# A four-layer graph network on one core: one value-product chunk, one weight load, one table load and one score row moved

## The chip, the cores and the metric

The kernel runs on one core of one Trainium2 chip. A core has five engines with queues of their own: TensorE (matmuls, here PE), VectorE (DVE), ScalarE (ACT), GpSimd (POOL) and SyncE (SP, which here only issues DMAs). They meet at semaphores alone. The metric is the device time of one execution in microseconds, as the median of several executions.

## What is computed

Four graph layers over 1250 nodes of 512 features and 20,000 edges, each followed by a residual addition and a layer norm. The change touches the first layer, an attention over the edges, and the fourth, which has four transformer blocks of four heads each:

```python
# layer 0
HW = h @ W;  s = HW @ a[:512, 0];  t = HW @ a[512:, 0]
e = leaky_relu(s[row] + t[col], 0.2)
att = segment_softmax(e, row)                 # over the edges of a node
agg = segment_sum(att[:, None] * h[col], row)
out = silu(agg) @ base_w.T + einsum('nip,oip->no', b_splines(agg), spline_w)
# layer 3, for each of 4 blocks
y = cond_layer_norm(x, cond, ...)
q, k, v = ((y @ w + b).reshape(N, 4, 128) for w, b in ...)     # q times 128 ** -0.5
attn = segment_softmax(sum(q[src] * k[dst]), src)
x = x + segment_sum(attn * v[dst], src).reshape(N, 512) @ wo + bo
y = cond_layer_norm(x, cond, ...)
x = x + relu(y @ m_w1 + m_b1) @ m_w2 + m_b2
```

## The kernel before

The edges are turned into a dense matrix of counts, 1250 by 1250. After that each attention is dense: a row tile of 125 nodes has its scores against all 1250 nodes, the logarithm of the count is added as a mask (a very negative number where there is no edge), and a softmax runs over the row. There are T = 10 row tiles. The semaphores and the order of every engine's work are written by hand; there is no scheduler.

**Counting (lines 1012 to 1034 and 1481 to 1507).** The edges are sorted by destination. WINDOWS = 50 windows of 25 destinations each are counted one after the other. For a window, VectorE makes pairs of one-hot tiles (`one_hot`, lines 1013 and 1014) and TensorE multiplies them into PSUM: one head product, then a loop of `extras` products whose number is data, then two more head products. Where a window begins and how many extras it has stands in a small table in SBUF, two windows to a 32-bit word. VectorE (line 1024) and TensorE (line 1494) each read it into registers, for LOADED = 10 windows (5 words) at a time, so five times each. VectorE may be two windows ahead of TensorE with head tiles, and one product ahead in the loop. After every second window TensorE also transposes a pair of windows (line 1478), and three times it does eight matmuls of the score row `t` (line 1471). ScalarE copies the results out (`item_taken` counts these copies) and takes the logarithm.

**First layer's attention (lines 1051 to 1077).** For row tile t, VectorE does `raw(t)`, which is two instructions: the raw score row (line 1055, from `t_row`, `t_row02` and the column `s08`) and the mask row (line 1056, from the logarithms). Then come `masked(t)` (line 1062, addition and row minimum) and, after ScalarE's exponential, `divide(t)`. All of it waits at line 1064 for the last of the 28 items, the last logarithms.

**Fourth layer's attention (line 1909 on for TensorE).** Block b, head h, n = 4b + h. For each row tile t: `scores(b, h, t)` writes 1250 scores into `psA` (three matmuls at line 1829, each listed twice in the trace, so x6). VectorE's `shift3` (line 1346) adds the mask and frees `psA`; ScalarE takes the exponential (906); VectorE the reciprocal (`recip3`, 1351); ScalarE multiplies by it (911); and VectorE's `turn3` (1358) transposes the row into `turned_p`. The product with the values of a head runs one head later on TensorE, in ten pieces, `chunk(n, c)` (1847, 16 matmuls each, in four PSUM strips). In the middle heads chunks come in pairs after odd row tiles; in the last head chunk t - 1 follows the scores of row tile t. Between them stand pieces of the next head's q and k projections (`piece`), of which the last head has none. When all ten chunks of a head are done, `take_strips` copies the four strips out, two on VectorE (1373) and two on ScalarE (917), and only then may the next head's first chunk start (`acc_taken`). `turned_p` is one buffer in two layouts by turns: row t of head n may be written only when chunk t of head n - 1 has been used (`chunk_used`). VectorE's order at each row tile is `shift3(i)`, `turn3(i - 1)`, `recip3(i)`, and in the first row tile of heads 2 and 3 also `take_strips(n - 2)`. ScalarE has its `take_strips(n - 2)` behind the first row's line 911.

**SyncE's queue in the attention (lines 585 to 610).** For each row tile it loads the mask of the row three ahead (lines 545 and 546, 610 KB, into one of three slots, as soon as `shift3` has freed the slot). In between it loads the values of heads (564) and the weights of what comes next: `wo` and `m_w1` at the last head's row 0, `m_w2` at its row 4, each 1 MB (486). They go into slots of WS that hold the q, k and v weights before. One wait in this queue holds all that stands behind it.

## Time and profile before

| | us |
|---|---|
| median of 3 runs | 2705.87 |
| lowest and highest | 2702.87, 2707.92 |
| the profiled execution | 2701.96 |
| its span, first to last instruction | 2700.1 |
| mean granted TensorE clock | 0.984 of full |

In the profiled execution counting lasts to 139 us, the first layer to about 600, the second and third to about 1060, and the four blocks from 1065, 1479, 1896 and 2308 on to the end. 1.9 us of the profiled time lie outside the span. A row of the timeline gives the start and duration of one or several equal instructions of an engine, and in brackets how long the engine was idle before and what released it. TensorE's matmuls overlap each other, so the time of a group of them is best read as the distance from its start to the start of the next group.

### The profile page before, as it was taken

What the parts mean: (1) busy time and instruction counts of PE and PEld (TensorE: products, weight loads), DVE (VectorE), ACT (ScalarE), POOL (GpSimd) and SP (SyncE); (2) the same over time, 40 slices, a digit from 0 to 9 for tenths busy, and PEclk for the clock granted to TensorE, in tenths of its full rate; (3) what the DMA queues carried; (4) which work ended last, traced back from release to release, by engine and by line L of the source; (5) the groups of instructions that cost most, each with busy time, mean ns of one, the idle gap of its engine ahead of it and who ended that gap; (6) DMA issues with size and microseconds to landing.
All of it is one profiled execution on the core that took longest, in us unless ns stands there. A gap on an engine that the chain in (4) does not pass through costs nothing.

```text
span 2700.1 us, 36818 instructions
## 1 busy us (share of the span) xinstructions
PE 2584.7 (96%) x14160; PEld 1514.4 (56%) x14160; DVE 1552.6 (58%) x2622; ACT 1112.8 (41%) x1492; POOL 114.4 (4%) x96
## 2 busy tenths in 40 slices
PE   7789999989999799999999999999999999999998
PEld 5575444459877444565644465644456644456654
DVE  6784857529999544555445555455455455355553
ACT  3344635328988512445321444311344411344511
POOL 0000000010000001000011000010100010100010
PEclk9989999988999899999999999999999999999999
DMA  4443111101112212567402566502566701566702
GB/s 133 143 151 120 62 63 62 65 20 38 55 38 76 66 36 76 164 142 175 91 18 69 154 153 162 122 18 64 135 147 149 166 18 39 145 151 140 186 1 76
DMA packets 168427, 262.45 MB, mean 97 GB/s; under 512 B 17080, under 2 KB 114958, under 8 KB 165825
## 3 DMA queue, kind: packets, MB, share of 16 engines
q1 hardware_dynamic: 167438, 258.98, 36.1%
q8 instruction: 114, 1.87, 0.3%
q10 hardware_dynamic: 816, 1.12, 0.1%
q14 instruction: 59, 0.48, 0.1%
HBM read 225.60 MB, written 34.44 MB: 96 GB/s over the span
## 4 chain that ended last, share of the span: by engine, by line
PE 86%; DVE 5%; issue 4%; ACT 2%; DMA 2%; DVEq 1%; SPq 0%; ACTq 0%
PE psA L1829 12%; PE psB L1877 7%; PE psC L1847 7%; PE psB L1847 5%; PE psD L1802 5%; PE psC L1802 5%; PE psB L1613 3%; PE psA L1613 3%; PE psC L1861 3%; PE psD L1861 3%; PE psC L1944 3%; PE psD L1944 2%; PE psC L1613 2%; PE psB L1661 2%; PE psD L1613 2%
## 5 line engine op out<-in xcount | busy, mean ns | idle before, releaser
L1847 PE MATMUL psC<-MP 32*128 32x320 f32 (+1 forms) x1280 | 370.9, 439 | 12.0 <-DVE MP L1358 6.6
L906 ACT ACTIVATE MP<-MP,cols 125x1250 f32<-125x1250 f32 x160 | 214.0, 1338 | 401.3 <-DVE cols L1346 401.3
L1847 PE MATMUL psD<-MP 32*128 32x320 f32 (+1 forms) x1280 | 371.0, 439 | 0.0
L1847 PE MATMUL psB<-MP 32*128 32x290 f32 (+3 forms) x2560 | 371.0, 428 | 0.0
L1847 PEld LDWEIGHTS psB<-MP 32*128 32x128 f32 (+1 forms) x2560 | 292.8, 186 | 11.6 <-issue 0.3
L1346 DVE CUSTOM_DVE_ANT_0 MP<-psA,OT 125x1250 f32<-125x1250 f32 x107 | 156.2, 1460 | 230.3 <-PE psA L1829 223.0
L1358 DVE STREAM_TRANSPOSE MP<-MP 128x1280 f32<-128x1280 f32 x160 | 241.4, 1509 | 64.9 <-PE psB L1847 64.9
L1847 PEld LDWEIGHTS psC<-MP 32*128 32x128 f32 (+1 forms) x1280 | 233.7, 187 | 58.6 <-issue 25.4
L911 ACT ACTIVATE MP<-MP,cols 125x1250 f32<-125x1250 f32 x160 | 214.0, 1338 | 94.3 <-DVE cols L1351 94.3
L1847 PEld LDWEIGHTS psD<-MP 32*128 32x128 f32 (+1 forms) x1280 | 233.7, 187 | 0.0
L1877 PE MATMUL psB<-XT,WS 128*128 128x512 f32 (+1 forms) x576 | 214.0, 514 | 0.0
L1829 PE MATMUL psA<-MP 128*125 128x512 f32 (+1 forms) x480 | 188.3, 527 | 11.6 <-DVE cols L1346 11.6
L1829 PE MATMUL psA<-QK 128*125 128x512 f32 (+1 forms) x480 | 183.5, 517 | 3.2 <-issue 2.4
L636 POOL TENSOR_TENSOR X<-X,bias 125x512 f32<-125x512 f32 x80 | 100.2, 1272 | 1924.5 <-DVE MP L1310 1201.2
L1877 PEld LDWEIGHTS psB<-XT,WS 128*128 128x128 f32 x576 | 108.2, 189 | 84.7 <-issue 84.2
L1829 PEld LDWEIGHTS psA<-MP 128*125 128x125 f32 x480 | 85.7, 188 | 123.9 <-issue 107.4
L885 ACT ACTIVATE cols<-moments,eps 125x1 f32<-125x1 f32 x90 | 26.5, 295 | 309.1 <-DVE moments L1293 309.1
L1829 PEld LDWEIGHTS psA<-QK 128*125 128x125 f32 x480 | 87.8, 187 | 112.1 <-issue 106.1
L1802 PE MATMUL psC<-WS,OT 128*125 128x512 f32 x320 | 144.6, 594 | 4.1 <-DVE OT L1373 4.1
L1802 PE MATMUL psD<-WS,OT 128*125 128x512 f32 x320 | 143.9, 592 | 0.0
L1346 DVE CUSTOM_DVE_ANT_0 MP<-psA,MP 125x1250 f32<-125x1250 f32 x53 | 77.4, 1460 | 108.8 <-PE psA L1829 106.7
L1303 DVE TENSOR_TENSOR X<-X,psC 125x512 f32<-125x512 f32 x40 | 27.5, 688 | 193.0 <-PE psC L1802 193.0
(329 smaller groups left out, 4429.4 us busy)
## 6 DMA issues: line engine op xcount, KB each, us to landing
OT<-mask_dram SPq DMA_DIRECT2D x107, 546.9 KB
MP<-mask_dram SPq DMA_DIRECT2D x53, 546.9 KB
MP<-value_dram SPq DMA_DIRECT2D x192, 128.0 KB, 4.2
MP<-in_spline_w SPq DMA_DIRECT2D x18, 1024.0 KB, 4.8
MP<-value_dram SPq DMA_DIRECT2D x64, 256.0 KB, 7.0
value_dram<-VH SPq DMA_DIRECT2D x40, 256.0 KB, 2.7
WS<-in_m_w SPq DMA_DIRECT2D x8, 1024.0 KB, 10.1
OT<-mask_dram SPq DMA_DIRECT2D x107, 63.5 KB
```

The source lines that it names most:

```text
L636: pool.tensor_tensor(X[0:TP, t, :], X[0:TP, t, :], bias3[0:TP, :], ALU.add).then_inc(bias3_added, 1)
L906: act.activation(p, p, ACT.Exp, bias=own(shift2, i), scale=-1.0, accum_out=own(den2, i)).then_inc(exped, 1)
L911: act.activation(p, p, ACT.Copy, scale=own(inv2, i)).then_inc(prob_ready, 1)
L1346: dve.tensor_tensor_reduce(strip_p[i % 2][0:TP, 0:N], psA[0:TP, 0:N], mask_slot[i % 3][0:TP, :], -1.0, NO_ROW, ALU.add, ALU.min, own(shift ...
L1358: dve.transpose(turned_at(n, t), strip_p[i % 2].rearrange("p (c x) -> p c x", x=128)).then_inc(turned, 1)
L1613: mm = pe.matmul(bank, basis[n % 3][:, c, TP * i:TP * (i + 1)], pslot[n % 3][:, c, :], start=(k == 0 and c == 0), stop=(k == NB - 1 and c ...
L1802: mm = pe.matmul(acc[t % 2][0:TP, :], tile_of(OT, f, t), w[:, f, :], start=(f == 0), stop=(f == FC - 1))
L1829: mm = pe.matmul(psA[0:TP, c0:c0 + w0], q[:, TP * t:TP * (t + 1)], k[:, c0:c0 + w0], start=True, stop=True)
L1847: mm = pe.matmul(strip_ps[a_][:, 0:T * w], values4[32 * a_:32 * a_ + rows, block, :], p_t[32 * a_:32 * a_ + rows, :, c, 32 * k:32 * k + w] ...
L1861: mm = pe.matmul(acc[t % 2][0:rows, :], XT[:, f, 128 * t:128 * t + rows], wslot[2][:, f, :], start=(f == 0), stop=(f == FC - 1))
L1877: mm = pe.matmul(piece_ps[:, 0:w0], wslot[s][:, f, DH * (h + 1):DH * (h + 2)], XT[:, f, c0:c0 + w0], start=(f == 0), stop=(f == FC - 1))
L1944: mm = pe.matmul(acc[k % 2][:, 0:w0], wslot[1][:, f, 128 * o:128 * (o + 1)], XT[:, f, c0:c0 + w0], start=(f == 0), stop=(f == FC - 1))
```

## The change

Four places are edited.

1. `LOADED` becomes WINDOWS: the whole table of 25 words is read in one load on each of the two engines.
2. `m_w2` is loaded at row 2 of the third head (h = 2), not at row 4 of the last.
3. The mask row is taken out of `raw(t)` into `mask_row(t)`. The first raw score row waits for item 12, the last piece of `t_row`, and the first mask row for item 28. The order of the other instructions on VectorE is the same.
4. Chunk 9 of the second head is not done in the third head's last row, but behind the last head's first score row.

```diff
--- before.py
+++ after.py
@@ -37,7 +37,7 @@
 PAIRS = WINDOWS // 2
 HEADS_W = 3
 PAD = 4
-LOADED = 10
+LOADED = WINDOWS
 ER = EC // 2
 KEY = 2048
 BIG = 1e30
@@ -604,7 +604,7 @@
                             weight(0, "wo", b)
                             sp.wait_ge(k_done, 3 * (n + 1))
                             weight(1, "m_w1", b)
-                        if h == HEADS - 1 and t == 4:
+                        if h == 2 and t == 2:
                             sp.wait_ge(v_ready, T * (b + 1))
                             weight(2, "m_w2", b)
                 values_load(b * HEADS + HEADS - 1, 3)
@@ -1053,6 +1053,8 @@
                 if t >= R:
                     dve.wait_ge(turned, t - R + 1)
                 dve.scalar_tensor_tensor(slot(t), t_row[0:TP, :], s08[0:TP, t:t + 1], t_row02[0:TP, :], ALU.add, ALU.max).then_inc(raw_ready, 1)
+
+            def mask_row(t):
                 dve.scalar_tensor_tensor(M[0:TP, t, :], log_c[0:TP, t, :], 1e28, log_c[0:TP, t, :], ALU.mult, ALU.min).then_inc(mask_ready, 1)
 
             def masked(t):
@@ -1061,19 +1063,24 @@
                 settle(dve)
                 dve.tensor_tensor_reduce(slot(t), slot(t), M[0:TP, t, :], -1.0, NO_ROW, ALU.add, ALU.min, own(shift2, t)).then_inc(shifted, 1)
 
-            dve.wait_ge(item_taken, PAIRS + len(COLS))
+            dve.wait_ge(item_taken, max(ROW_AT) + len(COLS))
             dve.wait_ge(s_in, 32)
             raw(0)
+            dve.wait_ge(item_taken, PAIRS + len(COLS))
+            mask_row(0)
             masked(0)
             raw(1)
+            mask_row(1)
             divide(0)
             masked(1)
             raw(2)
+            mask_row(2)
             masked(2)
             for t in range(1, T):
                 divide(t)
                 if t + 2 < T:
                     raw(t + 2)
+                    mask_row(t + 2)
                     masked(t + 2)
 
             def add_x1(t):
@@ -1910,11 +1917,14 @@
                     n = b * HEADS + h
                     for t in range(T):
                         scores(b, h, t)
-                        if h == HEADS - 1 and t:
+                        if h == HEADS - 1 and t == 0:
+                            chunk(n - 2, T - 1)
+                        elif h == HEADS - 1:
                             chunk(n - 1, t - 1)
                         elif h and t % 2:
                             chunk(n - 1, t - 1)
-                            chunk(n - 1, t)
+                            if h < HEADS - 2 or t < T - 1:
+                                chunk(n - 1, t)
                         if h == 0:
                             values(b, t)
                         piece(b, h, t)
```

TensorE where the last head of block 0 starts (L1829 are scores, L1847 are chunks; the last row of the chunk that is last in the third head comes first). Before:

```order
L1847 MATMUL psB<-MP 128x290
L1829 MATMUL psA<-MP 125x512 [waits shifted,k_done,q_done]
L1829 MATMUL psA<-MP 125x512
L1829 MATMUL psA<-MP 125x226
L1829 MATMUL psA<-MP 125x512 [waits shifted]
L1829 MATMUL psA<-MP 125x512
L1829 MATMUL psA<-MP 125x226
L1847 MATMUL psC<-MP 128x320 [waits v_done,values_in,acc_taken,turned]
```

And now, with scores at L1836 and chunks at L1854:

```order
L1854 MATMUL psB<-MP 128x290
L1836 MATMUL psA<-MP 125x512 [waits shifted,k_done,q_done]
L1836 MATMUL psA<-MP 125x512
L1836 MATMUL psA<-MP 125x226
L1854 MATMUL psC<-MP 128x320
L1854 MATMUL psD<-MP 128x320
L1854 MATMUL psB<-MP 128x320
L1854 MATMUL psB<-MP 128x290
...
L1836 MATMUL psA<-MP 125x512 [waits shifted]
L1836 MATMUL psA<-MP 125x512
L1836 MATMUL psA<-MP 125x226
L1854 MATMUL psC<-MP 128x320 [waits v_done,values_in,acc_taken,turned]
```

Two groups of scores stood next to each other; now the 16 matmuls of one chunk stand between them.

SyncE's queue in the third and last head of block 0 (in_m_w is an MLP weight). Before, rows 1 and 2 of the third head, and rows 4 and 5 of the last:

```order
L545 DMA OT<-mask_dram 112x1250 [waits m_in1,shifted]
L546 DMA OT<-mask_dram 13x1250
L545 DMA MP<-mask_dram 112x1250 [waits m_in2,shifted]
...
L486 DMA WS<-in_m_w 128x4x512 [waits v_ready]
L564 DMA MP<-value_dram 32x16x128 [waits values_in,chunk_used,value_out1,value_out0]
L564 DMA MP<-value_dram 32x16x128 x3
```

Now, rows 2 and 3 of the third head:

```order
L545 DMA OT<-mask_dram 112x1250 [waits m_in1,shifted]
L546 DMA OT<-mask_dram 13x1250
L486 DMA WS<-in_m_w 128x4x512 [waits v_ready]
L545 DMA MP<-mask_dram 112x1250 [waits m_in2,shifted]
L546 DMA MP<-mask_dram 13x1250
```

The weight went from ahead of the last head's large value load (4 DMAs of 256 KB) to between two masks of the third head.

VectorE where the first attention starts. Before:

```order
L1040 TENSOR_SCALAR att<-head_of_sb,cols 128x8 x7
L1055 SCALAR_TENSOR_TENSOR MP<-QK,cols 125x1250 [waits s_in,item_taken]
L1056 SCALAR_TENSOR_TENSOR MP<-MP 125x1250
L1062 ISA MP,cols<-MP 125x1250 [waits raw_ready,mask_ready]
L1062 ISA cols 125x1
```

Now (the mask row is L1058, the reduction L1064):

```order
L1040 TENSOR_SCALAR att<-head_of_sb,cols 128x8 x7
L1055 SCALAR_TENSOR_TENSOR MP<-QK,cols 125x1250 [waits s_in,item_taken]
L1058 SCALAR_TENSOR_TENSOR MP<-MP 125x1250 [waits item_taken]
L1064 ISA MP,cols<-MP 125x1250 [waits raw_ready,mask_ready]
L1064 ISA cols 125x1
```

The instructions are the same; the wait for the last item moved from the raw row to the mask row, and the raw row waits for an earlier item.

## Rows read from the trace of the kernel before

**Rows 1.** The page: the chain of waits that ended last, by engine.
```profile
PE 86%; DVE 5%; issue 4%; ACT 2%; DMA 2%; DVEq 1%; SPq 0%; ACTq 0%
```

**Rows 2.** The count-table loads: ns (minimum/median/maximum), first and last start.
```profile
L1024 DVEq TENSOR_LOAD <-WS x5: 593/1181/1931, 11.6 to 116.6; - x5
...
L1494 PEldq TENSOR_LOAD <-WS x5: 593/1248/1432, 14.1 to 117.4; - x5
```

**Rows 3.** Timeline, VectorE, counting: start, duration us, instruction, [idle before <- releaser].
```profile
40.01 0.29 DVE L1013 TENSOR_SCALAR OT<-VH,WS 125x250 bf16<-125x250 int16 x1 [0.26 <-PE psA L1484]
...
44.18 0.29 DVE L1013 TENSOR_SCALAR OT<-VH,WS 125x250 bf16<-125x250 int16 x1 [0.27 <-issue]
...
90.02 0.29 DVE L1013 TENSOR_SCALAR OT<-VH,WS 125x250 bf16<-125x250 int16 x1 [0.26 <-issue]
...
94.94 0.29 DVE L1013 TENSOR_SCALAR OT<-VH,WS 125x250 bf16<-125x250 int16 x1 [0.27 <-issue]
...
125.00 0.29 DVE L1013 TENSOR_SCALAR OT<-VH,WS 125x250 bf16<-125x250 int16 x1 [0.26 <-issue]
...
128.28 0.29 DVE L1013 TENSOR_SCALAR OT<-VH,WS 125x250 bf16<-125x250 int16 x1 [0.27 <-issue]
```

**Rows 4.** Timeline, TensorE and VectorE: first counting matmul, first long wait.
```profile
17.93 0.45 PE L1484 MATMUL psA<-OT 125*125 125x250 bf16 x1
...
19.19 0.29 DVE L1013 TENSOR_SCALAR OT<-VH,WS 125x250 bf16<-125x250 int16 x1 [3.61 <-PE psA L1500]
```

**Rows 5.** Timeline, VectorE: first score row and first mask row.
```profile
142.71 1.52 DVE L1055 SCALAR_TENSOR_TENSOR MP<-QK,cols 125x1250 f32<-125x1250 f32 x1 [2.24 <-ACT MP L670]
144.15 1.46 DVE L1056 SCALAR_TENSOR_TENSOR MP<-MP 125x1250 f32<-125x1250 f32 x1
```

**Rows 6.** Timeline, TensorE, block 0: end of the third head, start of the last.
```profile
1254.06 2.37 PE L1829 MATMUL psA<-QK 128*125 128x512 f32 x6 [0.21 <-DVE cols L1346]
...
1260.87 2.37 PE L1829 MATMUL psA<-MP 128*125 128x512 f32 x6
...
1264.97 2.37 PE L1829 MATMUL psA<-MP 128*125 128x512 f32 x6 [1.74 <-DVE cols L1346]
...
1268.68 0.50 PE L1847 MATMUL psC<-MP 32*128 32x320 f32 x1 [1.34 <-issue]
...
1271.04 2.37 PE L1829 MATMUL psA<-MP 128*125 128x512 f32 x6
...
1275.70 0.69 PE L1829 MATMUL psA<-MP 128*125 128x512 f32 x1
```

**Rows 7.** Timeline, VectorE and ScalarE, block 0: last head, first rows.
```profile
1266.42 0.17 DVE L1351 RECIPROCAL cols<-cols 125x1 f32<-125x1 f32 x1
...
1271.25 1.51 DVE L1358 STREAM_TRANSPOSE MP<-MP 128x1280 f32<-128x1280 f32 x1 [2.22 <-PE psB L1847]
...
1267.86 0.73 ACT L917 ACTIVATE OT<-psB 128x320 f32<-128x320 f32 x2
```

**Rows 8.** Stretches, third and last head: us, busy, PEclk, DMA share, GB/s.
```profile
1199.00:1261.00 62.00, 61.79 (x432) 38.29 (x430) 33.04 (x45) 30.07 (x36) 0.00 (x0) 1.00 0.64 145
1261.00:1307.00 46.00, 42.19 (x320) 24.95 (x324) 28.07 (x38) 25.98 (x30) 0.00 (x0) 1.00 0.95 224
```

**Rows 9.** Timeline, TensorE: later scores of last heads, blocks 0 to 2.
```profile
1304.45 2.37 PE L1829 MATMUL psA<-MP 128*125 128x512 f32 x6 [0.73 <-DVE cols L1346]
...
1719.75 3.66 PE L1829 MATMUL psA<-MP 128*125 128x512 f32 x6 [2.19 <-DVE cols L1346]
...
2116.28 2.37 PE L1829 MATMUL psA<-MP 128*125 128x512 f32 x6 [0.38 <-DVE cols L1346]
```

**Rows 10.** Timeline, VectorE, block 0: a masked row of the last head.
```profile
1302.92 1.46 DVE L1346 CUSTOM_DVE_ANT_0 MP<-psA,MP 125x1250 f32<-125x1250 f32 x1 [2.17 <-DMA MP<-mask_dram]
```

**Rows 11.** Timeline, SyncE's queue, last head: second MLP weight, next mask.
```profile
1285.23 1.47 SPq L486 DMA_DIRECT2D WS<-in_m_w  x1
1291.78 2.79 SPq L545 DMA_DIRECT2D MP<-mask_dram  x1
```

## The prediction

> **What bounds the kernel now.** I read the page's chain of waits first: 86% of it runs through TensorE [rows 1]. So an edit helps only if it takes idle time from TensorE, or shortens one of the few stretches in which TensorE waits for a chain on another engine. Then I went through TensorE's idle times in order of time and looked for those that the four edits touch. There are four places: the counting, the start of the first attention, the start of each last head, and the end of each last head. Everything behind such a place waits for semaphores and for nothing that has a time of its own, so I take it that time saved there arrives at the end in full. The sum is made against the profiled execution, 2701.96 us (span 2700.1).
>
> **One table load instead of five.** VectorE's load takes 0.59 to 1.93 us and TensorE's 0.59 to 1.43 [rows 2]. Neither engine does anything of its window meanwhile, and the first goes beside other work. For the other four I compare a window with a load to one of the same kind without. The distance between the head products of two windows is 128.28 - 125.00 = 3.28 us for an even window with two extras and no load. With the second load it is 44.18 - 40.01 = 4.17, with the fourth 94.94 - 90.02 = 4.92 [rows 3]. That is 0.9 and 1.6 us. The third load stands beside the eight score-row matmuls and four transposes that TensorE does then, so I give it nothing. The fifth is the short one, 0.59 us [rows 2], and I give it its length. Gone: 0.9 + 1.6 + 0.6 = 3.1 us. Added: the first load now brings 25 words, not 5. Until TensorE's first counting matmul at 17.93 us both engines have time: TensorE's load starts at 14.1, VectorE's at 11.6 [rows 2, 4], and VectorE soon stops for 3.6 us, for TensorE [rows 4]. If the load is no longer than the longest seen, 1.93 us, it costs nothing. If its time grows with the words, it is five times 0.59 to 1.93, so 3.0 to 9.7 us, and TensorE's would end at 17.1 to 23.8: 0 to 6 us later than now. I take 0.1 us, near the short end, since the same five words took three different times, so that waiting and not words seems to set the length. Sum: **-3.0 us**, between -3.1 and +2.9.
>
> The Trainium skill speaks against this edit: Runtime: NRT & Kernel Launch, section "Instruction fetch mechanics", says that a register load takes about 200 ns per register even in bulk. Five words would then take 1.0 us, which lies within the 0.59 to 1.93 us of rows 2, and 25 words an estimated 5.0 us; TensorE would start at 19.1 instead of 17.9, and the edit would bring 3.1 - 1.2 = 1.9 us.
>
> **First raw row ahead of the last logarithms.** VectorE is idle for 2.24 us until 142.71 and waits for ScalarE's last item [rows 5]. The raw row takes 144.15 - 142.71 = 1.44 us [rows 5] and fits into that. Its own wait is for item 12 and the column from DRAM, both long there. The mask row starts at 142.71 instead of 144.15, and with it all that follows: reduction, exponential, first transposes, first product. TensorE has been waiting for that chain. **-1.4 us**, between 0 (if the wait for the column were the late one) and -1.4.
>
> **The held chunk.** In the last head's first row nothing stands between two groups of scores. TensorE is idle 1.74 us before the second group, since `psA` is being masked, and 1.34 us before the first chunk of the next product [rows 6]. What ends the second wait is a chain: `shift3` of row 0, `turn3` of the third head's row 9, the reciprocal (1266.42), ScalarE's line 911, its two strip copies (from 1267.86, for 0.73, so to 1268.59), chunk at 1268.68 [rows 6, 7]. Now go through it with the chunk moved. Scores and one chunk take 1275.70 - 1271.04 = 4.66 us [rows 6]. The third head's last scores start at 1254.06; the last head's first scores then start one chunk earlier, at 1254.06 + 4.66 = 1258.72, and its second at 1258.72 + 4.66 = 1263.38 (`shift3` of row 0 is done 4.10 after its scores started, as from 1260.87 to 1264.97, so it is covered by the chunk). But the held chunk is also what `turn3` of the third head's row 9 waits for, because of the buffer's layout, and behind that `turn3` in VectorE's queue stand the reciprocal, the strip copies and the next `shift3`. In the steady rows a `turn3` starts 1271.25 - 1271.04 = 0.21 us after the scores behind its chunk [rows 6, 7], so now at 1263.59. Before, it started when `shift3` was done, which is when the second scores start, 1264.97, and the reciprocal followed 1.45 us later. So the chain comes 1264.97 - 1263.59 = 1.38 us earlier and the first chunk starts at 1267.30. TensorE keeps one wait of about 1.5 us there instead of two. The rows are the same in all four blocks to 0.01 us. **4 x -1.4 = -5.6 us**, between -4 x 1.0 (if the strips hold up the next `shift3`) and -4 x 1.74.
>
> **The second MLP weight.** In the last head SyncE has `m_w2` and a value load of 1 MB in its queue just ahead of a mask; the mask is issued 6.5 us after the weight, at 1291.78 [rows 11], and the row that needs it, at 1302.92, waits 2.17 us for it [rows 10]. On TensorE this shows as 0.73 us in block 0 and 2.19 us in block 1, both ahead of the scores of row 9 [rows 9]. In the second case the six matmuls behind the wait also take 3.66 us, instead of 2.37 as in the other two rows [rows 9]. In blocks 2 and 3 the same mask is just in time. With 1 MB less ahead of it, at 224 GB/s [rows 8] some 4.7 us, the mask comes early in every block. Gone: 0.73 + 2.19 + 1.29 = **-4.2 us**, between 0 (other runs may have other stalls, and something else may be late) and -8. The 0.38 us of block 2 [rows 9] stay: that is row 5's wait for row 4's mask, which stands behind `wo` and `m_w1`, and these are not moved. In the third head the DMA engines are 64% busy, against 95% in the last [rows 8], and masks have 62 us for ten rows instead of 46. 4.7 us more of transfer there is hidden; without that cover it would cost what it saves. The wait that it brings into SyncE's queue, for the values' matmuls of the first head, is over long before.
>
> **The sum.** -3.0 - 1.4 - 5.6 - 4.2 = -14.2: 2701.96 - 14.2 = 2687.8 us for an execution like the profiled one. The median of before lies 3.9 us above that. Part of it will be mask stalls that go, part not; I add 1.2 and say **2689 us**, 0.62% below the median. About 0.2%, 5.4 us, is what a measurement of this kernel can tell from no change.
>
> **Rivals.**
> *The weight was not what made the masks late.* The last head still moves nearly as much, and its rows come 1.4 us earlier. For it: the DMA engines are 95% busy over the whole head, and block 2's stall is not at the weight's place. Against: three blocks' margins fail or nearly fail at the one mask behind weight and values. It takes away the 4.2: 2692 to 2696 us.
> *The long load is paid by the word.* For it: SyncE's transfers aside, no row shows a longer load that costs no more. Against: the spread for equal words. At the mean of the five TensorE loads, 1.06 us for 5 words, the load takes 5.3 us and ends at 19.4, 1.5 us late; at the longest, 6 us late. 2690.5 to 2695 us.
> *The edits bring nothing together,* because one stretch has another bound: a saving at the start is eaten by a wait of the spline layer, or `turn3` behind the held chunk delays the next scores. Against: both chains were followed above. Some 2700 us.
> *Slower: the burst at row 0 starves row 4.* `wo`, `m_w1` and values, 2.5 MB, are issued about 2 us earlier, while the third head's transfers are still running, and the row that needs mask 4 comes 1.4 us earlier. If the landing does not move along, that wait grows in each block. It already shows once, 0.38 us [rows 9], so it starts from nearly nothing of margin. It decides only above (14.2 + 5.4) / 4 = 4.9 us a block, three times what the shift of 1.4 us can bring by itself; the time would be 2711 or more.
>
> **How the numbers follow.** Forecast 0.60; the masks stay late 0.17; the load is paid by the word 0.13; nothing 0.07; slower 0.03. The forecast's own bounds are 2683 to 2692: more mask stalls gone than in the profiled execution, or fewer. To leave out no more than 2 in 10 the range goes on to the second and third case: 2682 to 2697. The first three cases and a part of the fourth lie below 2700.5: faster 0.92, same 0.05, slower 0.03.
>
> **What would show it.** Right: one table load on each engine, and a distance of about 3.3 us for all even windows with two extras; TensorE's first counting matmul still near 18 us. The first raw row at about 142.71 - 2.24 - 3.0 = 137.5, and the mask row at 139.7, as soon as the last logarithm is done. In each last head scores, chunk, scores without idle time, then one wait of 1.5 us before the next chunk. No mask wait ahead of row 9's scores, and none in the third head. Wrong: a table load of over 4 us, idle time between the last head's chunk and its second scores, or DMA waits on VectorE's line 1346 in row 8 of the last head.

## The result, and the profile after

The changed kernel took 2677.09 us (median of 4 runs, 2674.53 to 2678.89) against 2704.37 (2700.37 to 2707.92) before: ratio 0.9904, 95% interval 0.9881 to 0.9926. The forecast was 2689, with a range down to 2682. It came out faster, as forecast, but by 27.3 us where 16.9 below the earlier median was forecast, and outside the range. The profiled execution took 2674.53 us.

The page of the changed kernel: span, busy times, TensorE's granted clock in 40 slices, chain of waits by engine.

```profile
span 2672.7 us, 36814 instructions
...
PE 2571.3 (96%) x14160; PEld 1502.9 (56%) x14160; DVE 1550.9 (58%) x2622; ACT 1113.4 (42%) x1492; POOL 113.3 (4%) x96
...
PEclk9989999989999899999999999999999999999999
...
PE 88%; DVE 4%; issue 3%; ACT 2%; DMA 1%; DVEq 1%; SPq 0%; ACTq 0%
```

The chain has the same shape as in [rows 1], with two points more of TensorE. The mean granted clock is 0.989, and was 0.984.

**The table loads** [rows 2, 4], by source line of the changed kernel: count, ns, first and last start.

```profile
L1024 DVEq TENSOR_LOAD <-WS x1: 2090/2090/2090, 11.2 to 11.2; - x1
...
L1501 PEldq TENSOR_LOAD <-WS x1: 2064/2064/2064, 14.5 to 14.5; - x1
```

25 words take 2.06 to 2.09 us, where 5 words took 0.59 to 1.93. TensorE's load ends at 16.6 and is hidden behind matmuls that TensorE has already been given. These 32 matmuls, before and after:

```profile
11.07 6.99 PE L1452 MATMUL psD<-cols,WS 128*128 128x2 f32 x32
...
11.47 6.99 PE L1459 MATMUL psD<-cols,WS 128*128 128x2 f32 x32 [0.84 <-DMA WS<-in_L_WT]
```

**Counting and first attention** [rows 4, 5]. Timeline of the changed kernel: first counting matmul, first transposes of the attention product.

```profile
18.32 0.45 PE L1491 MATMUL psA<-OT 125*125 125x250 bf16 x1
...
147.19 2.43 PE L1521 MATMUL psB<-ident_sb,MP 125*125 125x125 f32 x10 [4.32 <-DVE MP L1049]
```

VectorE between them: raw row, mask row, reduction of row 0.

```profile
137.63 1.52 DVE L1055 SCALAR_TENSOR_TENSOR MP<-QK,cols 125x1250 f32<-125x1250 f32 x1
139.96 1.46 DVE L1058 SCALAR_TENSOR_TENSOR MP<-MP 125x1250 f32<-125x1250 f32 x1 [0.81 <-ACT MP L670]
141.61 1.46 DVE L1064 CUSTOM_DVE_ANT_0 MP<-MP 125x1250 f32<-125x1250 f32 x1 [0.19 <-DVE MP L1058]
```

The first counting matmul comes 0.39 us later than before, but so do the 32 matmuls ahead of it, whose weights landed later: from their start to the first counting matmul it is 6.85 us in all 18 profiles of this document, with one load or five. The long load costs nothing there. From the first to the last counting matmul it is 121.6 us before and 118.4 after.

The raw row has moved ahead of VectorE's wait for ScalarE, of which 0.81 us is left. The same transposes before:

```profile
151.38 2.43 PE L1514 MATMUL psB<-ident_sb,MP 125*125 125x125 f32 x10 [5.88 <-DVE MP L1049]
```

They start at 147.19 now. These are 4.2 us; the two edits in front were to bring 4.4.

**Start of the last head** [rows 6]. TensorE, block 0: the third head's last scores, the last head's first and second, the first chunk of the next product, the third scores.

```profile
1241.31 2.37 PE L1836 MATMUL psA<-QK 128*125 128x512 f32 x6 [0.21 <-DVE cols L1353]
...
1245.97 2.37 PE L1836 MATMUL psA<-MP 128*125 128x512 f32 x6
...
1250.63 2.37 PE L1836 MATMUL psA<-MP 128*125 128x512 f32 x6
...
1254.50 0.50 PE L1854 MATMUL psC<-MP 32*128 32x320 f32 x1 [1.50 <-issue]
...
1256.86 2.37 PE L1836 MATMUL psA<-MP 128*125 128x512 f32 x6
```

From the third head's last scores to the last head's first, and from there to its second, it is 4.66 us each, with a chunk between; then one wait of 1.50, where 1.74 and 1.34 stood. The third scores start 1256.86 - 1241.31 = 15.55 us after the third head's last, against 1271.04 - 1254.06 = 16.98: 1.43 us less, in every block.

**Masks** [rows 9, 10]. Before, row 9's scores were late in blocks 0, 1 and also 2 (beside the 4.66 us of a steady row, 0.80, 2.26 and 0.51 us). Block 2, before:

```profile
2135.42 2.37 PE L1829 MATMUL psA<-MP 128*125 128x512 f32 x6 [0.44 <-DVE cols L1346]
```

After, TensorE, row 9's scores of the last head in blocks 0 and 1, without idle time ahead:

```profile
1289.65 2.37 PE L1836 MATMUL psA<-MP 128*125 128x512 f32 x6
...
1699.57 2.37 PE L1836 MATMUL psA<-MP 128*125 128x512 f32 x6
```

What is left of late masks stands on VectorE in row 4, and TensorE waits hardly for it (0.18 us in block 0):

```profile
1269.49 1.46 DVE L1353 CUSTOM_DVE_ANT_0 MP<-psA,OT 125x1250 f32<-125x1250 f32 x1 [1.55 <-DMA OT<-mask_dram]
...
1679.36 1.46 DVE L1353 CUSTOM_DVE_ANT_0 MP<-psA,MP 125x1250 f32<-125x1250 f32 x1 [1.31 <-DMA MP<-mask_dram]
```

**Where the rest lies.** The first scores of the four blocks, timeline of TensorE, before:

```profile
1065.08 2.34 PE L1829 MATMUL psA<-QK 128*125 128x512 f32 x6 [0.59 <-issue]
...
1478.94 2.34 PE L1829 MATMUL psA<-QK 128*125 128x512 f32 x6 [0.59 <-issue]
...
1895.89 2.34 PE L1829 MATMUL psA<-QK 128*125 128x512 f32 x6 [0.59 <-issue]
...
2308.22 2.34 PE L1829 MATMUL psA<-QK 128*125 128x512 f32 x6 [0.59 <-issue]
```

and after:

```profile
1052.33 2.34 PE L1836 MATMUL psA<-QK 128*125 128x512 f32 x6 [0.59 <-issue]
...
1462.44 2.34 PE L1836 MATMUL psA<-QK 128*125 128x512 f32 x6 [0.59 <-issue]
...
1872.37 2.34 PE L1836 MATMUL psA<-QK 128*125 128x512 f32 x6 [0.59 <-issue]
...
2282.30 2.34 PE L1836 MATMUL psA<-QK 128*125 128x512 f32 x6 [0.59 <-issue]
```

Block 0 starts 12.75 us earlier, though the edits in front of it were to bring 4.4 and brought 4.2. The block distances shrink by 3.75, 7.02 and 2.40 us, and the stretch behind the last block's start by 1.5. In them are 4 x 1.43 of the chunk and 3.8 of mask waits (0.6, 2.3 and 1.0 in blocks 0 to 2); the rest, 5.0, is in blocks 0 and 1 alone.

The granted clock says what these other 8.6 + 5.0 us are. Stretches before: the end of block 0's last head, the end of block 1's, one in the spline layer; columns as in [rows 8], the clock after the five engines' busy times.

```profile
1304.40:1318.40 14.00, 12.30 (x123) 9.44 (x127) 6.99 (x9) 6.17 (x8) 0.00 (x0) 0.88 0.38 84
1719.70:1735.70 16.00, 14.29 (x127) 10.29 (x131) 7.00 (x9) 6.17 (x8) 0.00 (x0) 0.79 0.32 72
551.00:561.00 10.00, 10.00 (x38) 6.06 (x39) 0.44 (x3) 0.00 (x0) 0.00 (x0) 0.66 0.00 0
```

The stretches that answer to them after, the third cut to the same work:

```profile
1289.60:1303.60 14.00, 12.34 (x151) 9.26 (x152) 6.97 (x9) 5.65 (x8) 0.00 (x0) 1.00 0.32 76
1699.50:1715.50 16.00, 14.34 (x179) 10.99 (x179) 6.97 (x9) 5.67 (x8) 0.00 (x0) 1.00 0.28 68
545.70:552.40 6.70, 6.70 (x39) 4.63 (x39) 0.42 (x3) 0.00 (x0) 0.00 (x0) 1.00 0.00 0
```

The clock has two levels, 1.2 and 2.4 GHz. A mean of 0.88 over 14 us is 3.4 us at the lower one, where TensorE does half as much: 1.7 us lost. 0.79 over 16 us is 6.7 us, 3.4 lost; 0.66 over 10 us is 6.8 us, 3.4 lost. After, in the first two, TensorE has as much idle time (its busy time is the same to 0.05 us) but works at full clock; in the third, the 38 or 39 matmuls that took 10.0 us take 6.7. So 1.7 + 3.4 = 5.1 us of blocks 0 and 1 are clock. The 8.6 us ahead of block 0 can be followed matmul by matmul, since the work is the same. The distance between the two executions grows by 1.0 us at 159 to 161 us of the time before, by 3.4 at 553 to 560 and by 3.1 at 581 to 587, each time inside a stretch (of 17.1, 6.8 and 6.8 us) in which the kernel before ran at the lower clock. The last 1.1 us are what remains of steps both ways between 593 and 622 us, where both have low clock, at different work. In the profiled pair, then, about half of the gain is what the edits take from the chain of waits, and half is clock, of which the sum held 1.3 us. Two executions can't tell whether the edits cause the second half. That is what the experiments ask.

### The profile page after: what moved, and what is told of

The parts are those of the page before. It is cut to its first block, busy times and chain, and to the rows that moved or that the text cites. A ratio compares the mean times of both kernels' runs of the same rounds, so it can differ in the third digit from the quotient of the medians.

```text
span 2672.7 us, 36814 instructions
## 1 busy us (share of the span) xinstructions
PE 2571.3 (96%) x14160; PEld 1502.9 (56%) x14160; DVE 1550.9 (58%) x2622; ACT 1113.4 (42%) x1492; POOL 113.3 (4%) x96
## 4 chain that ended last, share of the span: by engine, by line
PE 88%; DVE 4%; issue 3%; ACT 2%; DMA 1%; DVEq 1%; SPq 0%; ACTq 0%
PE psA L1836 13%; PE psC L1854 7%; PE psB L1884 7%; PE psB L1854 5%; PE psD L1809 5%; PE psC L1809 5%; PE psB L1620 3%; PE psA L1620 3%; PE psC L1868 3%; PE psD L1868 3%; PE psC L1954 3%; PE psB L1668 3%; PE psD L1954 3%; PE psC L1620 2%; PE psD L1620 2%
## 5 line engine op out<-in xcount | busy, mean ns | idle before, releaser
L1854 PE MATMUL psC<-MP 32*128 32x320 f32 (+1 forms) x1280 | 368.2, 436 | 12.7 <-DVE MP L1365 6.6
L1854 PE MATMUL psD<-MP 32*128 32x320 f32 (+1 forms) x1280 | 368.3, 436 | 0.0
L1854 PE MATMUL psB<-MP 32*128 32x290 f32 (+3 forms) x2560 | 368.3, 425 | 0.0
L1854 PEld LDWEIGHTS psB<-MP 32*128 32x128 f32 (+1 forms) x2560 | 289.2, 184 | 11.5
L1854 PEld LDWEIGHTS psC<-MP 32*128 32x128 f32 (+1 forms) x1280 | 231.2, 185 | 59.4 <-issue 28.1
L1854 PEld LDWEIGHTS psD<-MP 32*128 32x128 f32 (+1 forms) x1280 | 231.2, 185 | 0.0
L1836 PE MATMUL psA<-MP 128*125 128x512 f32 (+1 forms) x480 | 187.0, 524 | 1.0 <-DVE cols L1353 0.9
L1836 PE MATMUL psA<-QK 128*125 128x512 f32 (+1 forms) x480 | 183.5, 517 | 3.2 <-issue 2.4
L1836 PEld LDWEIGHTS psA<-QK 128*125 128x125 f32 x480 | 87.8, 187 | 112.0 <-issue 106.0
L1836 PEld LDWEIGHTS psA<-MP 128*125 128x125 f32 x480 | 85.2, 187 | 112.8 <-issue 109.5
## 6 DMA issues: line engine op xcount, KB each, us to landing
WS<-in_m_w SPq DMA_DIRECT2D x8, 1024.0 KB, 10.2
```

Of the source, the lines that this page charges most:

```text
L1836: mm = pe.matmul(psA[0:TP, c0:c0 + w0], q[:, TP * t:TP * (t + 1)], k[:, c0:c0 + w0], start=True, stop=True)
L1854: mm = pe.matmul(strip_ps[a_][:, 0:T * w], values4[32 * a_:32 * a_ + rows, block, :], p_t[32 * a_:32 * a_ + rows, :, c, 32 * k:32 * k + w] ...
```

## The experiments

Each kernel ran 5 to 12 times beside 17 to 29 runs of the kernel before on the same chip, in four groups of four kernels. For all I give the ratio to before, and split the median: **lost** is the time times one minus the mean granted clock, **rest** the time times the clock. Lost is an upper measure, since a low clock costs nothing while TensorE waits. Before, over 81 such runs: 2704.2 us, lost 46.0, rest 2657.1.

**Each edit alone.** One table load:

```diff
-LOADED = 10
+LOADED = WINDOWS
```

> The kernel before with the one table load alone. In the pair of profiled executions the counting ends 2.8 us earlier (3.1 us of loads gone, 0.4 us later start), but block 0 starts 12.7 us earlier, of which the raw row explains 1.4. Theory 1 (clock by edit): the remaining 8.5 us are stretches at TensorE's lower clock that one of the two front edits removes; if it is this one, it gives 8 to 12 us. Rival (clock by chance): the stretches at the lower clock come and go with the time at which the program happens to meet them; this edit gives 2.8 us in the timed runs, and up to 9 us more or less in a single profile.

Measured 2703.69 us, ratio 0.9990 (0.9971 to 1.0009), lost 47.3, rest 2657.0. By itself it can't be told from nothing, and the 8 to 12 us of the theory are out. Its profile shows the counting ending at 136.5 us against 139.5 to 142.0 in the profiles without it, so its own 3 us are there, in an execution that spreads by more than that. Over the ten profiles with one load the counting takes 119.3 us on average from its first to its last matmul, over the eight with five 122.6.

First raw row:

```diff
-            dve.wait_ge(item_taken, PAIRS + len(COLS))
+            dve.wait_ge(item_taken, max(ROW_AT) + len(COLS))
             dve.wait_ge(s_in, 32)
             raw(0)
+            dve.wait_ge(item_taken, PAIRS + len(COLS))
+            mask_row(0)
```

> The kernel before with the first raw row ahead of the last logarithms alone. Theory 1 (clock by edit): 1.4 us, or 5 to 10 us if it is this edit that removes the stretches at the lower clock in the first layer (the long one at 143.7 us was 17.1 us before and 13.7 after, right behind this edit's place). Rival (clock by chance): 1.4 us.

Measured 2701.31 us, 0.9984 (0.9969 to 0.9998), lost 44.6, rest 2655.9. From the last counting matmul to the first transposes it is 10.5 us, against 11.9 in all profiles without this edit: 1.4. The interval, 0.5 to 8.4 us in time, holds both the 1.4 of the rival and most of the theory's 5 to 10.

Second MLP weight:

```diff
-                        if h == HEADS - 1 and t == 4:
+                        if h == 2 and t == 2:
                             sp.wait_ge(v_ready, T * (b + 1))
                             weight(2, "m_w2", b)
```

> The kernel before with the second MLP weight in the third head alone. Theory 1 (mask waits bring the clock down): the masks' idle time, 3.8 us, and with it the lower clock that follows it in blocks 0 and 1, 5.0 us: together 8 to 9 us, with no stretch at the lower clock in the last heads of blocks 0 and 1. Rival (the clock there is chance): 3.8 us, and such stretches are still there in some block although no score row waits for a mask.

Measured 2696.65 us, 0.9968 (0.9957 to 0.9979), lost 43.1, rest 2652.9. The 8.7 us are what the theory forecast, but not in the way it said: the profile has 3.4 us of low clock at the end of the last head in all four blocks, though no score row there waits for row 8's mask.

Held chunk:

```diff
-                        if h == HEADS - 1 and t:
+                        if h == HEADS - 1 and t == 0:
+                            chunk(n - 2, T - 1)
+                        elif h == HEADS - 1:
                             chunk(n - 1, t - 1)
                         elif h and t % 2:
                             chunk(n - 1, t - 1)
-                            chunk(n - 1, t)
+                            if h < HEADS - 2 or t < T - 1:
+                                chunk(n - 1, t)
```

> The kernel before with the held chunk alone. Both theories: 4 x 1.44 = 5.8 us, one idle time of 1.5 us at the start of each last head in place of 1.74 and 1.34. Rival: the last head's rows come 1.4 us earlier and the weight is still in its old place, so that row 9 waits longer for row 8's mask: then it gives 5.8 less 4 x up to 1.4, so 0 to 5.8, with longer mask waits in the profile.

Measured 2696.32 us, 0.9964 (0.9943 to 0.9986), lost 45.8, rest 2652.3. The low clock at the end of the last heads is there in all four blocks. Its profile, 14 us from row 9's scores, blocks 0 to 3:

```profile
1303.50:1317.50 14.00, 12.34 (x123) 9.44 (x127) 6.94 (x9) 6.14 (x8) 0.00 (x0) 0.88 0.37 85
1718.00:1732.00 14.00, 12.22 (x127) 9.17 (x131) 7.07 (x11) 6.16 (x8) 0.00 (x0) 0.88 0.39 90
2132.00:2146.00 14.00, 12.09 (x99) 8.19 (x103) 7.20 (x11) 6.17 (x8) 0.00 (x0) 0.78 0.37 86
2547.00:2561.00 14.00, 11.90 (x119) 8.98 (x123) 7.38 (x11) 6.17 (x8) 0.00 (x0) 0.88 0.38 84
```

In this profile row 9's scores are late by 1.0, 3.0, 2.8 and 1.9 us, 8.7 together, where before had 3.6. That is what the rival said, yet the time fell by more than the edit's own 5.7; over its runs the longer waits don't show.

Against the median of before beside them, 2705.31, the four bring 1.6 + 4.0 + 8.7 + 9.0 = 23.3 us.

**All four again**, the diff shown ahead of the prediction, in full:

```diff
-LOADED = 10
+LOADED = WINDOWS
...
-                        if h == HEADS - 1 and t == 4:
+                        if h == 2 and t == 2:
```

> The changed kernel again, with all four edits, beside its parts on one chip. The single edits gave 1.6, 4.0, 8.7 and 9.0 us in their medians, 23.3 together, of which time times granted clock fell by 16.3 and the time lost to the lower clock (span times one minus the granted clock) by 3.2. The changed kernel's four runs lost 12.5 us less to the clock than the kernel before. Theory 1 (the edits together keep the clock up): again 2674 to 2680, time lost to the clock 31 to 36 us. Rival (its four runs were lucky): 2681 to 2690, lost to the clock 40 to 45 us.

Measured 2679.95 us against 2703.51, 0.9906 (0.9884 to 0.9928), lost 34.9, rest 2644.1. The result wasn't a lucky set of runs, though its 27.3 us are 23.6 here.

**In pairs.** The two edits in front:

```diff
-LOADED = 10
+LOADED = WINDOWS
...
+            mask_row(0)
```

> The kernel before with the two front edits (table load and raw row), without weight and chunk. Own time 2.8 + 1.4 = 4.2 us. Theory 1 with the gain in the first layer: 4.2 and 8 us of the lower clock ahead of block 0, so 12 us. Rival (clock by chance, or kept up by the last heads): 4 to 6 us, the sum of the single edits.

Measured 2694.05 us, 0.9969 (0.9951 to 0.9988), lost 40.4, rest 2655.0. And the two in the attention heads:

```diff
-                        if h == HEADS - 1 and t == 4:
+                        if h == 2 and t == 2:
...
+                        if h == HEADS - 1 and t == 0:
+                            chunk(n - 2, T - 1)
```

> The kernel before with weight and chunk, without the front edits. Own time 5.8 + 3.8 = 9.6 us. Theory 1 with the gain in the last heads (no mask wait, so no fall of the clock): 9.6 and 5 us, so 14 to 15, and up to 18 as the sum of the single edits. Rival: if row 8's mask is the weight's doing in no part, the chunk alone, 6 us.

Measured 2687.64 us, 0.9932 (0.9911 to 0.9954), lost 40.3, rest 2647.7. The first lies between the theory's 12 and the rival's 4 to 6, the second near the theory's 14 to 15. The pairs bring 9.5 and 15.9 us, 25.3 together, against 23.6 for all four. Either pair lowers the loss to the clock by some 6 us and both by 11: the clock's part belongs to neither alone.

**All but one.** Without the held chunk (against the changed kernel):

```diff
-                        if h == HEADS - 1 and t == 0:
-                            chunk(n - 2, T - 1)
-                        elif h == HEADS - 1:
+                        if h == HEADS - 1 and t:
                             chunk(n - 1, t - 1)
...
-                            if h < HEADS - 2 or t < T - 1:
-                                chunk(n - 1, t)
+                            chunk(n - 1, t)
```

> The changed kernel with the chunk back in its old place. Own time: 5.8 us slower than all four. Theory 1 (the two idle times at the start of each last head also bring the clock down, in some runs): 9 us slower than all four, as the edit alone gave 9.0. Rival: 5.8 and no more, with the same time lost to the clock.

Measured 2688.16 us, 0.9935 (0.9913 to 0.9957), lost 39.0, rest 2651.0. That is 8.2 us above all four, near the theory's 9: rest is 6.9 above, where the chunk's own part is 5.7, and lost 4.1.

Without the weight:

```diff
-                        if h == 2 and t == 2:
+                        if h == HEADS - 1 and t == 4:
                             sp.wait_ge(v_ready, T * (b + 1))
                             weight(2, "m_w2", b)
```

> The changed kernel with the second MLP weight back in the last head's row 4. Alone, the weight edit gave 8.7 us. Theory 1 (row 8's mask is late and TensorE waits, then the clock falls): 4 us of mask waits ahead of row 9's scores in two or more blocks and a lower clock after them, 7 to 10 us slower than all four. Rival: with the held chunk the rows come 1.4 us earlier and all four blocks wait, so 12 us or more slower than all four.

Measured 2692.08 us, 0.9963 (0.9949 to 0.9978), lost 35.0, rest 2651.7, 12.1 us above all four, more than the theory's 7 to 10. In the profile three blocks wait and not four, as the rival had it (row 9's scores are 0.3, 1.7 and 1.9 us late in blocks 1 to 3). The profile is of the fastest of its seven runs by far, 2678.59, and not of a typical one. Timeline, TensorE, row 9's scores in blocks 2 and 3:

```profile
2111.62 2.37 PE L1836 MATMUL psA<-MP 128*125 128x512 f32 x6 [1.66 <-DVE cols L1353]
...
2523.43 2.37 PE L1836 MATMUL psA<-MP 128*125 128x512 f32 x6 [1.80 <-DVE cols L1353]
```

The mask waits are back, in this execution with no loss of clock behind them. Over its runs the weight is worth 7.6 us of rest, more than the 3.8 that the profiled pair shows, since the waits come in other blocks and lengths in every execution. All 18 profiles together settle it: in the eight without the weight edit row 9's scores are late by 3.0 to 8.7 us in the four blocks together, 5.2 on average, and in the ten with it by nothing in any block. The rival that the weight wasn't what made the masks late is out. The profiles also show clock that goes with these waits. Of the ten of 2.1 to 4.8 us, eight have low clock in them or right behind; of the twelve of 0.3 to 1.9 us, none.

**Filling TensorE's waits instead of removing them.** If it is the wait that lets the clock drop, matmuls of no use in it should keep the clock up at no cost. At the end of the last heads TensorE waits 1.66 us for `turn3`. There 13 such matmuls were put into the changed kernel:

```diff
+                for _ in range(13):
+                    pe.matmul(bank_A[0][:, 0:256], warm_f[:, 0:128], warm_f[:, 0:256], start=True, stop=True)
                 condition_pair(2 * b + 1, 0)
```

> The changed kernel, and at the end of each last head, after its last row is masked, 13 extra matmuls of ones (128x256, bf16) on TensorE, whose result is overwritten: about 1.4 us of work in the 1.66 us for which TensorE waits for the last transpose. In the profiled executions a stretch of 3.4 us at the lower clock stood there in 1 to 2 of the 4 blocks of the changed kernel, and in all 4 of the kernel before and of most single edits. Theory 1 (the idle time brings the clock down, and the lower clock costs 1.7 us each time): no such stretch at any last head's end, and 1.7 to 3.4 us faster than all four edits. Rival (the clock falls there for another reason): the same number of stretches and the same time, or up to 4 x 1.4 us slower if the extra work does not fit.

Measured 2675.96 us against 2702.54, 0.9907 (0.9895 to 0.9920), lost 32.1, rest 2643.8. The same in the kernel before:

```diff
+                for _ in range(13):
+                    pe.matmul(bank_A[0][:, 0:256], warm_f[:, 0:128], warm_f[:, 0:256], start=True, stop=True)
                 condition_pair(2 * b + 1, 0)
```

> The kernel before with the same 13 extra matmuls at the end of each last head. It had such a stretch in blocks 0, 1 and 3, and a second one in block 1 right behind the mask wait. Theory 1: the stretches at the end vanish and only those that follow a mask wait stay, 4 to 7 us faster than the kernel before, so that about half of the 11 us by which the change lowered the time lost to the clock comes without any of its edits. Rival: no difference, and the four edits' effect on the clock needs the edits.

Measured 2700.46 us, 0.9994 (0.9984 to 1.0004), lost 40.6, rest 2658.2. The profiles do as the theory says. All four stretches of the filled changed kernel:

```profile
1290.50:1304.50 14.00, 14.00 (x164) 10.33 (x165) 6.97 (x9) 5.56 (x8) 0.00 (x0) 1.00 0.33 76
1700.50:1714.50 14.00, 14.00 (x164) 10.34 (x165) 6.97 (x9) 5.61 (x8) 0.00 (x0) 1.00 0.33 77
2110.40:2124.40 14.00, 14.00 (x164) 10.31 (x165) 6.97 (x9) 5.62 (x8) 0.00 (x0) 1.00 0.32 76
2520.40:2534.40 14.00, 14.00 (x164) 10.34 (x165) 6.96 (x9) 5.56 (x8) 0.00 (x0) 1.00 0.30 77
```

No idle time and full clock. In the kernel before one low stretch is left, behind a mask wait, where three of four blocks had one. The times follow in part. Neither pair shows it by itself: the kernel before gains 2.1 us in its median, with an interval that holds no change, where the theory had 4 to 7, and the changed one has a median 4.0 us below that of all four but the same ratio to before. A least-squares sum over all runs of this section, with a term for each edit and each fill, gives this fill 4.0 ± 2.3 us of time (lost -4.5 ± 1.8, rest +0.5 ± 1.3), and 3.3 ± 2.9 when each of the four groups of runs may have a level of its own. So it probably brings a few us, all from the clock.

Filling three places of the changed kernel (the third, ahead of the MLP's way back, has 56 matmuls behind a wait for `skip_added`):

```diff
             pe.wait_ge(x_in, 16 * T)
+            for _ in range(20):
+                pe.matmul(warm_ps[:, 0:256], warm_f[:, 0:128], warm_f[:, 0:256], start=True, stop=True)
             turn_p(0)
...
+                if t == 0:
+                    pe.wait_ge(skip_added, T - 1)
+                    for _ in range(56):
+                        pe.matmul(bank_A[0][:, 0:256], warm_f[:, 0:128], warm_f[:, 0:256], start=True, stop=True)
                 pe.wait_ge(gelu_done, FC * (chunk_end(t) + 1))
```

> The changed kernel with the same filling at the end of the last heads and in two more waits of TensorE: 20 extra matmuls ahead of the first transposes of the first attention (idle 4.3 us, then 13.7 us at the lower clock) and 56 ahead of the transposes behind the gelu (idle 7.7 us, then 17.1 us at the lower clock). Theory 1: these two stretches vanish or get much shorter, and with them some 3 and 4 us; with the end of the heads 8 to 10 us faster than all four edits. Rival (the lower clock there falls on work that waits for other engines anyway, or the extra work delays the chain): 0 to 3 us.

Measured 2678.08 us, 0.9913 (0.9899 to 0.9928), lost 26.8, rest 2649.9. The clock's loss fell by 8 us against all four and the rest rose by 6, and the 8 to 10 us of the theory didn't come. The profiles show it for the third place. The last products ahead of the extra matmuls, in the changed kernel and in this one:

```profile
868.21 2.32 PE L1688 MATMUL psD<-MP,WS 125*64 125x125 f32 x40
...
871.02 2.32 PE L1690 MATMUL psD<-MP,WS 125*64 125x125 f32 x40
```

From there to block 0's first scores it is 184.1 us with 17.1 us of low clock behind the wait, and 184.6 with 10.2. That low clock stood where other engines set the time. A higher mean clock is not by itself a faster kernel.

**Which edit in front.** From the first profiles I had read a pattern: the long half-clock stretch at the first attention was 17.1 us in every profile without the raw row moved (and without a fill there), 13.7 in every one with it, and block 0 began earliest with it. So the clock's part in front would hang on the raw row, by way of the shorter wait ahead of the first transposes. Four kernels tested that. All but the raw row:

```diff
-            dve.wait_ge(item_taken, max(ROW_AT) + len(COLS))
+            dve.wait_ge(item_taken, PAIRS + len(COLS))
             dve.wait_ge(s_in, 32)
             raw(0)
-            dve.wait_ge(item_taken, PAIRS + len(COLS))
-            mask_row(0)
...
```

> All edits but the raw row. Its own part is 1.4 us. Theory (the raw row also carries a part of the clock gain, since it shortens TensorE's wait ahead of the first attention's transposes from 5.9 to 4.3 us): the half-clock stretch there is 17.1 us long again instead of 13.7, block 0's first scores start at 1059 to 1063 us instead of 1052 to 1059, the loss to the clock (median span times one minus the mean granted clock) is 38 to 42 us, and the time is 2685 to 2689 us. Rival (the clock gain of the front belongs to the table load, or to chance): loss near 34, time 2680 to 2683.

Measured 2681.95 us against 2704.41, 0.9931 (0.9911 to 0.9951), lost 36.2, rest 2645.5. Its profile has 6.68 us of idle time ahead of those transposes (timeline, TensorE), and still the clock over the 22 us there is 0.69, as in the changed kernel, and not 0.61 as in the kernel before, whose stretch of 22 us comes last here:

```profile
148.59 2.44 PE L1514 MATMUL psB<-ident_sb,MP 125*125 125x125 f32 x10 [6.68 <-DVE MP L1049]
```

```profile
139.00:161.00 22.00, 13.91 (x99) 13.55 (x99) 20.34 (x26) 9.27 (x14) 0.00 (x0) 0.69 0.74 242
```

```profile
142.00:164.00 22.00, 14.70 (x90) 14.34 (x90) 20.54 (x26) 8.29 (x14) 0.00 (x0) 0.61 0.74 242
```

Block 0's scores start at 1053.8. The time, 2.0 us above all four, is the rival's. The pattern is broken by this one profile, though it holds in the other fourteen without a fill at that wait, so whether the raw row makes the short stretch more frequent stays open. All but the table load:

```diff
-LOADED = WINDOWS
+LOADED = 10
```

> All edits but the one table load. Its own part is 2.8 us. Theory (the clock gain of the front belongs to the raw row): the half-clock stretch at the first attention stays at 13.7 us, loss to the clock 33 to 36 us, time 2681 to 2685 us. Rival (it belongs to the load): loss 38 to 42, time 2686 to 2690.

Measured 2681.30 us, 0.9918 (0.9897 to 0.9939), lost 36.2, rest 2643.7, and the stretch is 13.7 us: near the theory's 2681 to 2685, but it is only 1.4 us above all four, where the load's own work is 3.2, and so within noise. The kernel before with its first wait filled:

```diff
             pe.wait_ge(x_in, 16 * T)
+            for _ in range(20):
+                pe.matmul(warm_ps[:, 0:256], warm_f[:, 0:128], warm_f[:, 0:256], start=True, stop=True)
             turn_p(0)
```

> The kernel before with 20 matmuls of no use ahead of the first attention's first transposes, where TensorE waits 5.9 us; they take 4.4 us and change no other engine's work. Theory (that wait is what the long half-clock stretch hangs on): the stretch is 13.7 us or less instead of 17.1, block 0's first scores start before 1061 us instead of at 1063 to 1066, loss to the clock 41 to 44 instead of 46, time 2 to 5 us less, ratio 0.998 to 0.9993. Rival (the wait is not the cause, or what the clock gives is lost elsewhere, as with the fill at the heads' ends): 0.9994 to 1.0005, and first scores where they were.

Measured 2704.12 us, 0.9997 (0.9981 to 1.0012), lost 46.0, rest 2657.4. Its profile, timeline of TensorE and the 22 us there:

```profile
146.50 4.43 PE L1546 MATMUL psB<-ones_f 128*128 128x256 bf16 x20
152.32 1.35 PE L1514 MATMUL psB<-ident_sb,MP 125*125 125x125 f32 x10 [1.39 <-DVE MP L1049]
```

```profile
143.00:165.00 22.00, 18.02 (x110) 16.23 (x110) 20.52 (x26) 8.37 (x14) 0.00 (x0) 0.69 0.75 243
```

Filled, less low clock there, and no gain: block 0's scores start at 1066.0. And all four with it:

```diff
             pe.wait_ge(x_in, 16 * T)
+            for _ in range(20):
+                pe.matmul(warm_ps[:, 0:256], warm_f[:, 0:128], warm_f[:, 0:256], start=True, stop=True)
             turn_p(0)
```

> All four edits with the same 20 matmuls, where the wait is 4.3 us. They end about as the chain that TensorE waits for does, so they may delay it by up to 0.7 us. Theory: the half-clock stretch is 6.8 to 10 us instead of 13.7, loss to the clock 28 to 32, time 2676 to 2679 us against 2680 for all four. Rival: loss falls but the rest rises by the same, as with the fill in three places, where rest was 2649.9 against 2644.1: 2679 to 2682.

Measured 2679.26 us, 0.9914 (0.9895 to 0.9934), lost 33.5, rest 2645.8: 0.7 us below all four. Over both kernels this fill is worth 0.8 ± 2.3 us. Nothing here bears out the theory that the front's clock hangs on that one wait, but a gain of 2 or 3 us isn't excluded.

**Taken together.** Eleven of these kernels are combinations of the four edits. A least-squares sum over their 91 runs and the 81 of before, in us, with 95% bounds, beside what the profiles show of each edit's own work (for the table load and the weight as means over all 18 profiles):

| edit | time | of it rest | of it lost | own, in the profiles |
|---|---|---|---|---|
| one table load | -2.5 ± 1.8 | -0.2 ± 1.0 | -2.2 ± 1.4 | -3.2 |
| raw row | -4.8 ± 1.8 | -1.5 ± 1.0 | -3.3 ± 1.4 | -1.4 |
| weight | -8.5 ± 1.9 | -5.6 ± 1.1 | -2.9 ± 1.5 | -5.2 |
| held chunk | -8.7 ± 2.0 | -5.5 ± 1.1 | -3.2 ± 1.6 | -5.7 |
| sum | -24.4 ± 2.4 | -12.8 ± 1.3 | -11.6 ± 1.8 | -15.5 |

A sum without interaction fits, but one of some 4 us between two edits would not be seen; each edit alone lowers the mean loss by only 0.7 to 2.1 us. Three of the four bring more than their own work, 9 us in all. The table load's own time shows under lost: the counting has 12.0 us of low clock on average in the eight profiles with five loads, 4.8 in the ten with one, as it would be if a part of it stood in the waits for the loads; its time is its own. At the ends of the last heads, over the 14 us from row 9's scores, the profiles say the same: low clock in 3 or 4 of 4 blocks in each of the seven kernels without the held chunk and without the fill there (before among them), and in only_chunk; in 0 to 2 of 4 where the chunk stands beside another edit and nothing is filled there (1, 1, 1, 0, 2, 1, and 1 with the first wait filled).

## Why the prediction was wrong

- **What bounds the kernel** held: removed idle time of TensorE arrives at the end. The step that failed is in the sentence behind it, that what follows a place "waits for semaphores and for nothing that has a time of its own", so that time saved "arrives at the end in full" and no more. TensorE's own speed changes along the way. The sum had 1.29 us of clock in it, those of block 1's row 9, and nothing elsewhere; the runs show 11.6 ± 1.8 us of loss to the clock gone. Rest fell by 12.8 where the sum had 12.9 without its clock term, so by this split the clock is the whole distance between 14.2 forecast and 24.4 measured. By the edits' own work in the profiles, 15.5 us, it is 7.6 us of clock beyond the 1.3 in the sum and 2.6 of own work, nearly all of it mask waits that the one execution didn't show.
- **One table load**, -3.0: right. 3.2 in the profiles, 2.5 ± 1.8 in the runs. The load of 25 words took 2.06 and 2.09 us and cost nothing at the first counting matmul, where 0.1 was taken. The rival of payment by the word is out. By the Trainium skill (Runtime: NRT & Kernel Launch, "Instruction fetch mechanics") the load would take an estimated 5.0 us at 200 ns per register; the trace, with 2.06 and 2.09, doesn't agree, and decides.
- **Raw row**, -1.4: right in the chain to a tenth (11.9 to 10.5 us), but in the runs 4.8 ± 1.8. It is the least explained of the four: no trace shows where the other 3.4 us come from.
- **Held chunk**, -5.6: right. 1.43 us in each block, one wait of 1.50, no idle time ahead of the second scores, as worked out; in the runs rest falls by 5.5 and the time by 8.7.
- **Weight**, -4.2: the mechanism was right, all waits ahead of row 9's scores are gone. The size came from one execution, and the sum missed a third late mask in it: block 2's, called just in time, was 0.51 us late. Eight profiles have 5.2 us of these waits on average; over the runs it is 5.6 ± 1.1 of rest and 8.5 of time. The 0.38 us in block 2, which were to stay, came back in other blocks instead: with the weight edit or without it, row 5's scores are late by 0.7 us on average in the four blocks together. The 1.2 us added on the way from the profiled execution to the median don't matter beside that: the changed kernel's median lies 2.6 above its profiled execution.
- **Rivals**: masks stay late, load by the word, nothing, starved row 4: none occurred. Row 4's masks are late by 1.3 to 1.6 us on VectorE in blocks 0 and 1, which is where the slower rival looked, but TensorE waits 0.18 us for it. No rival led below 2682. A case in which less idle time also brings back clock was missing, although the 3.66 us matmuls behind the 2.19 us wait in [rows 9] showed the mechanism, and the mean clock of before, 0.984, bounded it: 0.016 x 2702 = 43 us.

The clock's part is caused by the edits, in the sense that it comes with each of three of them in combination after combination. For the weight a part of the way is seen: the long mask waits are gone, and with them the low clock that followed eight of ten. For the held chunk and the raw row the mechanism stays open. Filling the 1.66 us wait at the ends of the last heads removes the low clock there and probably brings a few us, so that wait has to do with it; the one wait ahead of the first attention isn't shown to. That one removed wait in front helps a stretch hundreds of microseconds later wasn't shown by any trace.

## What to carry to other kernels

On a kernel that TensorE bounds, read the granted clock over the stretches around each wait that an edit removes, and give the forecast a case in which the clock returns with it; here it was worth more than half as much again as the edits' own work. Don't chase the clock's mean by itself: where other engines set the time, matmuls of no use raised it and gave nothing; only at the heads' ends is a gain likely, 4.0 ± 2.3 us. And take the price of a wait that moves from execution to execution (a late mask) from several executions, not from the profiled one.

## What the runs showed of the hardware

- Loss to the granted clock differs between executions of one program: 37.7 to 54.2 us over the 81 runs of before, a standard deviation of 3.2 us, larger than that of the rest (2.8). The time's is 4.6 us, so a dozen runs on either side leave an estimated ± 3.7 us, and the table load's 2.5 can't be seen that way.
- The clock falls behind waits of only 1.66 us at the ends of the last heads, in some executions and not in others with the same instructions and the same idle time there: 0.88 over 14 us in the kernel before, 1.00 in the same place after, with 12.30 and 12.34 us of busy time. In the kernel without the weight edit waits of 1.66 and 1.80 us ahead of row 9's scores left the matmuls at 2.37 us, where 2.19 us in [rows 9] had been followed by 3.66.
- A register load of 25 words took 2.06 to 2.09 us, 1.1 to 3.5 times one of 5 words (0.59 to 1.93). The long one is also the steady one: 2.06 to 2.10 in all ten profiles that have it, where loads of 5 words took 0.59 to 2.36 over the other eight.
- Of the 10.0 us of the spline layer shown above, 6.8 were at the lower clock, and the same matmuls took 3.3 us less at full clock throughout: where TensorE has no waits, half of a low stretch is lost.
